# A state-space scan over four batches: one written-out stream of 64 steps in place of a loop over the batches

### What does this kernel compute?

```python
dt = soft_clamp(softplus(x @ Wdt.T + bdt), 0.001, 0.1, 0.5)
B_param, C_param = x @ WB.T, x @ WC.T
dA = exp(soft_clamp(dt[..., None] * A, -8.0, 8.0, 0.5))
dB = dt[..., None] * B_param[:, :, None, :]
def step(h, inp):
    dAt, dBt, xt, Ct = inp
    h = dAt * h + dBt * xt[..., None]
    h_norm = sqrt(sum(h * h, axis=(1, 2), keepdims=True))
    h = h * minimum(20.0 / (h_norm + 1e-08), 1.0)
    y = einsum('bdn,bn->bd', h, Ct) + Dp * xt
    return h, y
```

### Which lines change?

The loop over the batches goes. Each engine runs the 64 steps as one stream of written-out instructions, numbered `i = 16 b + n`, with constant wait values. The inputs and the decay of a batch's first steps no longer stand behind the end of the batch before. The read of a batch's sums of squares on VectorE (`read_norm`) and the copy of its result on ScalarE (`take_y`) stand in the third step of the next batch, and after the last step for the last batch. In TensorE's order `norm` runs two steps behind instead of one. The loop-related semaphore increments (`settled`) on ScalarE and GpSimd go. The matrix products, element-wise operations and buffers are the same in number and size.

```diff
+            NS = B * N_ST
+            two = lambda a: a.rearrange("p (c t) -> p c t", c=CPB)
+            last = lambda i: i % N_ST == N_ST - 1
             def pe_scan(pe):
                 pe.wait_ge(bc_done, B)
-                with pe.Fori(0, B) as b:
...
+                def inputs_row(i):
+                    if i:
+                        pe.wait_ge(u_done, i)
+                    broadcast(0, i, 0, bb_full)
+
+                def outputs_row(i):
+                    if i:
+                        pe.wait_ge(c_copied, i)
+                    broadcast(N_ST, i, 2, cb_full)
+
+                def norm(i):
+                    b, n = divmod(i, N_ST)
+                    if b and n == 0:
+                        pe.wait_ge(norm_read, b)
+                    pe.wait_ge(sq_ready, i + 1)
+                    for c in range(CPB):
+                        ins = pe.matmul(psum[0:1, 4 + c, :], ones_b[:, :], sq[:, i % 2, c * CH:(c + 1) * CH],
+                                        start=n == 0, stop=last(i))
+                    ins.then_inc(sq_used, 1)
+
+                def sum_y(i):
+                    b, n = divmod(i, N_ST)
+                    if b and n == 0:
+                        pe.wait_ge(y_added, b)
+                    pe.wait_ge(hc_done, i + 1)
...
+                for i in range(NS):
+                    if i + 2 < NS:
+                        inputs_row(i + 2)
+                    if i + 1 < NS:
+                        outputs_row(i + 1)
+                    if i >= 2:
+                        sum_y(i - 2)
+                    if i >= 2:
+                        norm(i - 2)
+                for i in (NS - 2, NS - 1):
+                    sum_y(i)
+                    norm(i)
 
             def act_scan(act):
...
+                for i in range(NS):
+                    decay(i)
+                    copy_c(i)
+                    if i > N_ST and i % N_ST == 2:
+                        take_y(i // N_ST - 1)
+                    if i:
+                        squares(i - 1)
+                squares(NS - 1)
+                take_y(B - 1)
 
             def dve_scan(dve):
                 dve.wait_ge(dt_done, 2 * B)
-                with dve.Fori(0, B) as b:
...
+                def scan(i):
+                    dve.wait_ge(u_done, i + 1)
+                    dve.wait_ge(da_ready, i + 1)
+                    if i >= 2:
+                        dve.wait_ge(sq_ready, i - 1)
+                        dve.wait_ge(hc_done, i - 1)
+                    dve.tensor_tensor_scan(h_st[:, i % 2, :], d_a[:, i % 2, :], u_in[:, i % 2, :], 0.0,
+                                           ALU.mult, ALU.add).then_inc(scan_done, 1)
+
+                def read_norm(b):
                     dve.wait_ge(sq_used, N_ST * (b + 1))
-                    dve.tensor_reduce(small[0:1, 14, ds(b, 1)], psum[0:1, 4:6, :], AX.XY, ALU.max).then_inc(norm_read, 1)
+                    dve.tensor_reduce(small[0:1, 14, b:b + 1], psum[0:1, 4:6, :], AX.XY, ALU.max).then_inc(norm_read, 1)
+
+                inputs(0)
+                inputs(1)
+                for i in range(NS):
+                    scan(i)
+                    if i + 2 < NS:
+                        inputs(i + 2)
+                    if i > N_ST and i % N_ST == 2:
+                        read_norm(i // N_ST - 1)
+                read_norm(B - 1)
                 dve.wait_ge(norm_read, B)
...
             def pool_scan(pool):
-                with pool.Fori(0, B) as b:
...
-                        settled(pool)
...
+                for i in range(NS):
+                    pool.wait_ge(c_copied, i + 1)
+                    pool.wait_ge(scan_done, i + 1)
+                    if i >= 2:
+                        pool.wait_ge(hc_used, i - 1)
+                    pool.tensor_tensor(hc[:, i % 2, :], c_sb[:, i % 2, :], h_st[:, i % 2, :], ALU.mult)\
+                        .then_inc(hc_done, 1)
```

More of the change, by code:

```diff
@@ new lines, in broadcast @@
+                def broadcast(row, i, bank, full):
+                    b, n = divmod(i, N_ST)
+                    for c in range(CPB):
+                        ins = pe.matmul(psum[:, bank + c, :], sel[0:96, row + n, :],
+                                        bc[0:96, b * S + c * CH:b * S + (c + 1) * CH], start=True, stop=True)
+                    ins.then_inc(full, 1)
+                def inputs_row(i):
+                    if i:
+                        pe.wait_ge(u_done, i)
+                    broadcast(0, i, 0, bb_full)
@@ new lines, in sum_y @@
+                def sum_y(i):
+                    b, n = divmod(i, N_ST)
+                    if b and n == 0:
+                        pe.wait_ge(y_added, b)
+                    pe.wait_ge(hc_done, i + 1)
+                    for c in range(CPB):
+                        ins = pe.matmul(psum[:, 6 + c, :], ident[:, :], hc[:, i % 2, c * CH:(c + 1) * CH],
+                                        start=n == 0, stop=last(i))
+                    ins.then_inc(hc_used, 1)
+                inputs_row(0)
@@ new lines, in pe_scan @@
+                outputs_row(0)
+                inputs_row(1)
+                for i in range(NS):
[10 more added lines that the diff above has]
+                    norm(i)
@@ L1183, in act_scan @@
             def act_scan(act):
-                link = Chain(act, t_link)
                 act.wait_ge(a_done, 1)
                 act.wait_ge(dt_done, 2 * B)
[L1187 to L1206, removed]
-                    act.wait_ge(hc_used, N_ST * (b + 1))
-                    act.activation(seq(y_t, b).rearrange("p (c t) -> p c t", c=CPB), psum[:, 6:8, :], ACT.Copy)\
-                       .then_inc(y_added, 1)
@@ new lines, in act_scan, with decay, squares @@
+                link = Chain(act, t_link)
+                def decay(i):
+                    b, n = divmod(i, N_ST)
+                    if i >= 2:
+                        act.wait_ge(scan_done, i - 1)
+                    link(act.activation(d_a[:, i % 2, :], dt[:, b * S:(b + 1) * S], ACT.Tanh, scale=a16_f[:, n:n + 1]))
+                    act.activation(d_a[:, i % 2, :], d_a[:, i % 2, :], ACT.Exp, scale=16.0).then_inc(da_ready, 1)
+                def squares(i):
+                    act.wait_ge(scan_done, i + 1)
+                    if i >= 2:
+                        act.wait_ge(sq_used, i - 1)
+                    act.activation(sq[:, i % 2, :], h_st[:, i % 2, :], ACT.Square).then_inc(sq_ready, 1)
@@ new lines, in take_y, with copy_c @@
+                def take_y(b):
+                    act.wait_ge(hc_used, N_ST * (b + 1))
+                    act.activation(two(y_t[:, b * S:(b + 1) * S]), psum[:, 6:8, :], ACT.Copy).then_inc(y_added, 1)
+                def copy_c(i):
+                    act.wait_ge(cb_full, i + 1)
+                    if i >= 2:
+                        act.wait_ge(hc_done, i - 1)
+                    act.activation(two(c_sb[:, i % 2, :]), psum[:, 2:4, :], ACT.Copy).then_inc(c_copied, 1)
+                for i in range(NS):
[5 more added lines that the diff above has]
+                        squares(i - 1)
@@ L1211, in dve_scan @@
+                squares(NS - 1)
+                take_y(B - 1)
             def dve_scan(dve):
-                two = lambda a: a.rearrange("p (c t) -> p c t", c=CPB)
                 dve.wait_ge(dt_done, 2 * B)
-                with dve.Fori(0, B) as b:
[L1216 to L1235, removed]
-                    dve.wait_ge(sq_used, N_ST * (b + 1))
-                    dve.tensor_reduce(small[0:1, 14, ds(b, 1)], psum[0:1, 4:6, :], AX.XY, ALU.max).then_inc(norm_read, 1)
@@ new lines, in inputs @@
+                def inputs(i):
+                    b = i // N_ST
+                    dve.wait_ge(bb_full, i + 1)
+                    if i >= 2:
+                        dve.wait_ge(scan_done, i - 1)
+                    dve.tensor_tensor(two(u_in[:, i % 2, :]), psum[:, 0:2, :], two(dtx[:, b * S:(b + 1) * S]), ALU.mult)\
+                       .then_inc(u_done, 1)
+                def scan(i):
+                    dve.wait_ge(u_done, i + 1)
+                    dve.wait_ge(da_ready, i + 1)
+                    if i >= 2:
+                        dve.wait_ge(sq_ready, i - 1)
+                        dve.wait_ge(hc_done, i - 1)
+                    dve.tensor_tensor_scan(h_st[:, i % 2, :], d_a[:, i % 2, :], u_in[:, i % 2, :], 0.0,
+                                           ALU.mult, ALU.add).then_inc(scan_done, 1)
@@ L1245, in pool_scan @@
             def pool_scan(pool):
-                with pool.Fori(0, B) as b:
[L1247 to L1251, removed]
-                        settled(pool)
-                        pool.tensor_tensor(hc[:, n % 2, :], c_sb[:, n % 2, :], h_st[:, n % 2, :], ALU.mult)\
-                            .then_inc(hc_done, 1)
+                for i in range(NS):
+                    pool.wait_ge(c_copied, i + 1)
+                    pool.wait_ge(scan_done, i + 1)
+                    if i >= 2:
+                        pool.wait_ge(hc_used, i - 1)
```

(2 more changed lines are left out.)

### What did one profiled run look like?

The page is one execution under the profiler, slowest core; times in us unless marked ns, Lnnn a source line. Parts: engine busy times, 40 slices in busy tenths (PEclk is TensorE's granted clock), DMA queues, the critical chain, the costliest instruction groups (busy, mean ns, idle before and its releaser), DMA issues.

```text
span 3796.2 us, 55528 instructions
## 1 busy us (share of the span) xinstructions
PE 3194.9 (84%) x17784; PEld 1380.6 (36%) x17784; DVE 2570.5 (68%) x5123; ACT 1744.4 (46%) x2260; POOL 408.4 (11%) x327
## 2 busy tenths in 40 slices
PE   4599999899984777558999998999658999999996
PEld 1134434356651222212434434666521222222224
DVE  7677767345556888677777762555678888888843
ACT  1045555623324777311555554332101666666673
POOL 5100000000000455450000000000140000000001
PEclk8589999999996888776999998999865999999997
DMA  3300100000000000021010100000160101111000
GB/s 87 90 17 17 26 21 21 1 1 0 0 4 6 0 0 0 24 75 54 25 24 18 25 9 1 1 0 0 24 147 5 28 18 30 30 30 28 18 5 27
DMA packets 63551, 88.91 MB, mean 23 GB/s; under 512 B 11240, under 2 KB 38376, under 8 KB 62568
## 3 DMA queue, kind: packets, MB, share of 16 engines
q1 hardware_dynamic: 63320, 85.86, 9.2%
HBM read 59.87 MB, written 22.54 MB: 22 GB/s over the span
## 4 chain that ended last, share of the span: by engine, by line
PE 63%; DVE 19%; issue 9%; POOL 5%; ACT 3%; SPq 1%; DMA 1%; DVEq 1%; POOLq 0%; ACTq 0%
PE psum L394 15%; PE psum L461 13%; PE psum L732 11%; PE psum L488 9%; PE psum L721 6%; DVE m_max L526 5%; DVE m_max L528 4%; DVE q_stack L1231 4%; ACT e_t L619 2%; POOL q_stack L1253 1%; PE psum L1163 1%; PE psum L397 1%; PE psum L492 1%; PE psum L427 1%; PE psum L202 1%
## 5 line engine op out<-in xcount | busy, mean ns | idle before, releaser
L619 ACT ACTIVATE e_t<-psum 128x1024 f32<-128x1024 f32 (+3 forms) x1280 | 1104.7, 897 | 709.5 <-PE psum L488 381.7
L394 PE MATMUL psum<-k_stack,q_stack 96*128 96x512 bf16 (+3 forms) x2560 | 883.7, 379 | 180.0 <-DMA k_stack<-k_dram 68.6
L526 DVE TENSOR_REDUCE m_max<-psum 128x1 f32<-128x512 f32 (+3 forms) x1536 | 792.0, 553 | 316.2 <-PE psum L394 174.0
L528 DVE TENSOR_REDUCE m_max<-psum 128x4 f32<-128x512 f32 x1024 | 649.7, 685 | 152.3 <-PE psum L394 142.6
L488 PE MATMUL psum<-q_stack,k_stack 120*128 120x512 bf16 (+4 forms) x2560 | 719.7, 353 | 30.0 <-issue 20.5
L394 PEld LDWEIGHTS psum<-k_stack,q_stack 96*128 96x128 bf16 x2560 | 224.9, 98 | 1017.3 <-DVE m_max L528 452.6
L461 PE MATMUL psum<-e_t,v_unit 128*9 128x512 f32 (+3 forms) x5120 | 592.0, 534 | 1.3 <-ACT e_t L619 0.7
L732 PE MATMUL psum<-h_t,k_stack 128*128 128x512 f32 x1024 | 467.2, 600 | 8.6 <-DVE e_t L820 8.6
L861 ACT ACTIVATE e_t<-psum 128x512 f32<-128x512 f32 x256 | 152.0, 597 | 498.9 <-PE psum L732 498.8
L820 DVE TENSOR_TENSOR e_t<-e_t,psum 128x512 f32<-128x512 f32 x256 | 175.1, 687 | 290.2 <-ACT e_t L861 288.6
L488 PEld LDWEIGHTS psum<-q_stack,k_stack 97*128 97x128 bf16 (+1 forms) x2560 | 242.8, 99 | 233.5 <-ACT e_t L619 72.7
(11 more groups left out here) (164 smaller groups left out, 2646.3 us busy)
## 6 DMA issues: line engine op xcount, KB each, us to landing
q_stack<-q_dram SPq DMA_DIRECT2D x144, 192.0 KB
q_dram<-q_parts SPq DMA_DIRECT2D x120, 128.0 KB, 2.3
k_stack<-k_dram SPq DMA_DIRECT2D x48, 192.0 KB
k_stack<-k_dram SPq DMA_DIRECT2D x96, 48.0 KB
k_stack<-in_w SPq DMA_DIRECT2D x2, 2048.0 KB, 14.1
k_dram<-k_parts SPq DMA_DIRECT2D x24, 128.0 KB
q_stack<-m_t SPq DMA_DIRECT2D x64, 48.0 KB
q_stack<-in_zero_rows SPq DMA_DIRECT2D x3, 768.0 KB
```

Source lines behind the costliest of these rows:

```text
L394: ins = pe.matmul(psum[:, n % 2, 0:w], q_stack[0:SROWS, head, qt * P:(qt + 1) * P], k_stack[0:SROWS, g if causal else head, c * CH:c * CH ...
L526: ins = dve.tensor_reduce(m_max[:, qt, s, c:c + 1], psum[:, n % 2, 0:w], AX.X, ALU.max)
L528: ins = dve.tensor_reduce(m_max[:, qt, s, 4 * c:4 * c + 4], psum[:, n % 2, :].rearrange("p (j k) -> p j k", k=P), AX.X, ALU.max)
L619: act.activation(e_t[:, k % 2, 2 * p:2 * p + 2, off:CH], psum[:, 3 + 2 * p:5 + 2 * p, off:CH], ACT.Exp).then_inc(e_ready, 1)
```

### How long did it take before?

| What | Value |
|---|---|
| Time, median of 3 runs | 3791.73 us (3790.78 to 3796.89) |
| Profiled execution, own time | 3797.92 us |
| Profiled execution, span | 3796.2 us |
| Granted TensorE clock, mean of the span | 0.901 |
| Busy over the span | PE 84%, DVE 68%, ACT 46%, POOL 11% |
| Chain that ended last | PE 63%, DVE 19%, issue 9%, POOL 5% |
| Scan instructions (line 1231) | 64, median 3428 ns, from 1227.7 to 1551.0 us |

### What did the forecast say?

VectorE was taken to bound the steps inside a batch, with drains lost between batches. Three drains removed, about 29 us, less 3.6 us for reads, gave 3791.7 - 26 = 3766 us, range 3756 to 3778.

### Did it help?

Run time stayed within half a per cent, down by 0.49%.

The changed kernel takes 3774.36 us (median of five executions, 3770.29 to 3781.05) where the kernel before takes 3791.73 us (3790.78 to 3796.89). The ratio is 0.9951, with an interval of 0.9937 to 0.9966: some 13 to 24 us less. The profiled execution took 3775.48 us, its span is 3773.7 us against 3796.2 us, and its mean granted TensorE clock 0.907 against 0.901.

The account below looks back on a forecast made before the run.

Parts of the forecast that it names:

- VectorE sets the pace at 4.68 us a step: Inside a batch of the scan, VectorE sets the pace: scan follows scan at 4.68 us, mixed early steps at 4.70.
- About 9.7 us lost at each of three boundaries, 29 in all, and 1.2 us each for the read, so 26 us: Between batches, removing the drain at three boundaries saves about 29 us; reads staying on VectorE give 3.6 us back.
- The norm one step later has slack, and the saving reaches the end whole: Later `norm` has slack in two-deep buffers; a barrier follows the scan, so about 26 us should reach the end.
- The way to a slower result, scans that keep waiting for GpSimd: Moved reads, copies and norms upset the rhythm: 0.88 us more on 64 steps, 3822 us; slower by over 0.2%: chance 0.03.

### Why was the prediction right in its range, and what it missed?

**Main cause.** The gain is the removal of the drain between batches, the time at a batch's end in which its last sums and its last norm product are made and nothing of the next batch runs: the next batch's inputs and decay no longer stand behind them. From the start of the first scan to the start of the last one the time fell from 323.3 to 295.4 us, 27.9 us over three boundaries. Writing the loop out in its old order left that stretch at 323.4 us, so it is the order and not the loop's own instructions. No single wait carried it: with the loop kept and the last norm product merely moved ahead of the last sums, VectorE's wait for it fell from 9.08 to 1.96 us, but the stretch only to 315.6 us, since the next batch's B row, from which VectorE makes its inputs, and the decay still stood behind the same sums. With inputs and decay streamed ahead but the read of the sums of squares right behind the batch's last scan it was 309.0 us, and with the read in the next batch's second step 297.4 us. So the early inputs and decay gave about half of the gain, and the late read the rest. A late read without the early inputs and decay was not run, and ScalarE's copy of the result, which moved with them, was not taken apart from them.

**VectorE sets the pace at 4.68 us a step.** Right as a number: after the change it is 4.64 us, with VectorE busy for 284.4 of 295.4 us. But part of that busy time is a wait for GpSimd. In steady steps of the changed kernel this is what a step is made of (timelines of VectorE and of GpSimd):

```profile
1291.64 1.23 DVE L1238 TENSOR_TENSOR q_stack<-psum,v_all 128x1024 f32<-128x1024 f32 x1
1292.78 3.40 DVE L1247 TENSOR_TENSOR_SCAN q_stack<-q_stack 128x1024 f32<-128x1024 f32 x1
```

```profile
1291.67 2.36 POOL L1275 TENSOR_TENSOR q_stack<-k_stack,q_stack 128x1024 f32<-128x1024 f32 x1 [2.28 <-DVE q_stack L1247]
```

A scan that meets no GpSimd work takes 2.27 us. This one is noted for 3.40: it ends at 1296.18, 2.15 us after GpSimd's product ended at 1294.03, about as if it had begun only there. GpSimd's product in turn waits 2.28 us for each scan, and 2.36 + 2.28 = 4.64 us is the step. So by these rows the scan and the product take turns, and the two together set the pace; no run took one of them away. The Trainium skill, "SBUF — State Buffer", section "Who interferes with whom", says that a VectorE instruction with two SBUF inputs contends with a GpSimd instruction that reads SBUF, and that the ports which they share are an exclusive lock. The trace agrees, with the 1.1 us (3.40 - 2.27) that the scan takes longer beside GpSimd's product. The change leaves this wait as it was: the kernel before has scans of 2.28 and 3.43 us.

**About 9.7 us lost at each of three boundaries, 29 in all, and 1.2 us each for the read, so 26 us.** Right for the stage: 27.9 us. The boundaries cost 1.9, 1.2 and 1.2 us after the change. That the read's 1.2 us fits is in part luck, for the loss takes another way: the read's own time is made up by the scan behind it, which meets no GpSimd work (2.27 us in place of 3.40). What is lost comes, by the waits of the trace, through TensorE, which waits 3.0 us for the read before the next batch's first norm product, and makes ScalarE's decay late: a scan waits 0.91 us for it at the first boundary and 0.49 at the other two, and the next one is noted for 4.33, 3.99 and 3.99 us in place of 3.40. Steps that are 0.03 to 0.04 us shorter gave some 2 us more, which had not been counted. The semaphore increments that the change drops on ScalarE and GpSimd are a candidate for these: the written-out old order kept them and its scans stayed at 3.43 us, while the changed kernel's take 3.40. They were not taken away alone.

**The norm one step later has slack, and the saving reaches the end whole.** The first half held: with the norm product two steps behind the steady steps kept 4.64 us, and with it one step behind and the read in the second step the stretch was 297.4 us, 2.0 more. The second half is the step that failed. Of the 27.9 us, the end shows 18.6 (13 to 24) in one comparison and 21.2 (16 to 26) in another, so some 7 to 9 us did not reach the end. The forecast of 3766 us was 8 us low, and the time of 3774.4 us lay in the upper part of the range of 3756 to 3778. What the runs show of it: with 24 row reductions put in front of the third layer (the one behind the scan's layer), 27.1 us in the trace, so that this layer began as late as before, the kernel was 25.4 us slower, so the loss does not hang on when that layer starts. The old order written out lost 4.6 us (1 to 8) at the end with no gain in the stage, and a kernel that kept its loop and gained 10.4 us up to the third layer, by the norm product moved ahead of the last sums, showed all of it at the end. That points to the longer written-out program, but is one looped kernel against four written-out ones and the padded one.

Where it is paid is open. From the first scan to the end of the traced execution the changed kernel took 22.8 us less than the kernel before in its first trace and 26.6 in its second, so those traces hold only 5.1 and 1.3 us of the loss behind the stage. The traced execution of the kernel before was itself 6.2 us above that kernel's median. The third layer took 1117 to 1120.5 us in the traces of written-out kernels and 1116.0 and 1116.3 in the two with a loop, but single executions of the first layer differ by nearly 4 us too. Where it was longest, at 1120.5 us, TensorE's granted clock was 0.66 in its first 125 us in place of 0.70, and 160 matmuls kept it busy there for 65.9 us in place of 60.3; no run shows what lowered that clock.

**The way to a slower result, scans that keep waiting for GpSimd.** It did not come about: the changed kernel has one such idle wait, of 0.96 us, where the kernel before had nine, 8.6 us in all.

### What carries over to other kernels?

Where a pipeline is drained at the end of each round of a loop, count what all engines do in the gap, not only the wait that the trace names longest: several queues can hold the next round at once, as here, and freeing one then moves the wait to the next. Put the next round's first inputs into each queue ahead of the last results of this one, and read the results some steps later, when they are ready; then look what still waits for that read, as TensorE did here for 3.0 us. Writing a loop out is only a means to that order; here it brought nothing by itself, and a gain in a stage should be checked at the end of the program before it is believed whole: of 27.9 us here, 18.6 and 21.2 arrived.

### What did the runs show of the hardware that was not expected?

- Writing out the four rounds of the loop over the batches, in the same order, changed the scan stage by 0.1 us (323.3 to 323.4), and the whole program by a ratio of 1.0012 (1.0003 to 1.0022). The Trainium skill, "Runtime: NRT & Kernel Launch", section "Instruction fetch mechanics", says that a taken branch outside the fetched window stalls the fetch, and gives this as a reason to unroll. No run here shows such a gain; a stall at the loop's end that the wait of 9 us hid is not excluded.
- With the batches in one stream but the read of the sums right behind a batch's last scan, a pause of TensorE of 4.84 us was followed by a granted clock of 0.50, the 1.2 GHz level, over the next 6.2 us, in which the sums of one step took 3.62 us in place of 1.88. So VectorE's wait of 3.37 us for the read came back a second time, through TensorE and ScalarE, as a wait of 1.40 us some 14 us later.
- In the changed kernel TensorE pauses for 3.0 us at each boundary. Behind the first pause the granted clock was 0.64 over 4.7 us, and that boundary cost 1.9 us; behind the other two it was 1.00, and they cost 1.2 us each.
